# First means of the second graph layer placed between the eigenvectors' last products, without the wait for the dense experts' last residuals

### Which function is being tuned?

```python
x = x + _L0_gnn_ref(_layernorm(x), adj, ...)
x = x + _L0_ffn_ref(_layernorm(x), ...)      # 32 experts, computed densely, relu at the end
x = x + _L1_gnn_ref(_layernorm(x), adj, ...) # U of eigh: U @ (relu((U.T @ f) @ W1 + b1) @ W2 + b2)
x = x + _L1_ffn_ref(_layernorm(x), ...)      # 8 experts, two for each token
```

### Which lines change?

The two last requests of the eigenvectors write banks 2 and 3 of PSUM in place of 0 and 1. The means of the first group's tile 0 are issued between these requests, those of tile 1 behind them. TensorE no longer waits for the experts' last bank; its wait and VectorE's for `f0 out` move to step 1 of the graph layer. The wait for UU on TensorE goes. ScalarE waits for the last residual (`room`) ahead of its first squares.

```diff
@@ VectorE
             ask_pe(v.tensor_scalar(ZZ[:, 0, :], y, s(16), 2.0, ALU.mult, ALU.mult))
-            ask_pe(v.tensor_copy(ZZ[:, 1, :], PS[0:NODES, 0, 0:NODES]))
-            ch(v.tensor_copy(UU[:, :, :], PS[0:NODES, 1, 0:2 * NODES].rearrange("p (a b) -> p a b", a=2)))
+            ask_pe(v.tensor_copy(ZZ[:, 1, :], PS[0:NODES, 2, 0:NODES]))
+            ch(v.tensor_copy(UU[:, :, :], PS[0:NODES, 3, 0:2 * NODES].rearrange("p (a b) -> p a b", a=2)))
             v.nop().then_inc(mixes_ready, 1)
...
-            dve.wait_ge(S["f0", "out"], 1)
             small.restart()
             for step in range(GROUPS1 + 2):
                 g, h, d = step, step - 1, step - 2
+                if step == 1:
+                    dve.wait_ge(S["f0", "out"], 1)
@@ ScalarE
+            act.wait_ge(S["f0", "room"], GROUP + NT)
             for step in range(GROUPS1 + 1):
@@ TensorE
-            pe.wait_ge(S["f0", "bank"], GROUP + NT)
+            def means(g, tiles=range(G1)):
+                for u in tiles:
+                    mm(PS[:, u, :], mean_w[:, :], X[:, tok(g * G1 + u)], start=True, stop=True).then_inc(S["g1", "mean"], 1)
+
             asked()
-            mm(PS[0:NODES, 0, 0:NODES], ZZ[:, 0, :], I64, start=True, stop=True).then_inc(eig_pe, 1)
+            mm(PS[0:NODES, 2, 0:NODES], ZZ[:, 0, :], I64, start=True, stop=True).then_inc(eig_pe, 1)
+            means(0, (0,))
             asked()
-            mm(PS[0:NODES, 1, 0:NODES], QT[:, :], ZZ[:, 1, :], start=True, stop=True)
-            mm(PS[0:NODES, 1, NODES:2 * NODES], ZZ[:, 1, :], QT[:, :], start=True, stop=True).then_inc(eig_pe, 1)
-
-            pe.wait_ge(S["f0", "out"], 1)
-            pe.wait_ge(mixes_ready, 1)
+            mm(PS[0:NODES, 3, 0:NODES], QT[:, :], ZZ[:, 1, :], start=True, stop=True)
+            mm(PS[0:NODES, 3, NODES:2 * NODES], ZZ[:, 1, :], QT[:, :], start=True, stop=True).then_inc(eig_pe, 1)
+            means(0, (1,))
...
-                if g < GROUPS1:
-                    for u in range(G1):
-                        mm(PS[:, u, :], mean_w[:, :], X[:, tok(g * G1 + u)], start=True, stop=True).then_inc(S["g1", "mean"], 1)
+                if step == 1:
+                    pe.wait_ge(S["f0", "out"], 1)
+                if 0 < g < GROUPS1:
+                    means(g)
```

### Where does the old version spend its time?

One profiled execution on the slowest core, in us unless ns is written; L12 is line 12 of the kernel. 1 busy time (PEld: TensorE's weight loads), 2 busy tenths in 40 slices (PEclk: granted clock), 3 DMA queues, 4 the chain that ended last, 5 costly groups with the idle time before them and its releaser, 6 DMA issues.

```text
span 1572.1 us, 20858 instructions
## 1 busy us (share of the span) xinstructions
PE 1266.0 (81%) x4794; PEld 788.3 (50%) x4794; DVE 1195.6 (76%) x6237; ACT 663.2 (42%) x1364; POOL 361.7 (23%) x392
## 2 busy tenths in 40 slices
PE   4767766898877888797999999998888249999970
PEld 3656653343444333476333333337777237778850
DVE  7888887988888789644999997873666627777764
ACT  2333323744454443321333333323444138888850
POOL 1000000000000003313600000010677725665560
PEclk8555556999999888888999999998889669999995
DMA  9339920000000000000400000000111147877749
GB/s 352 100 117 352 354 73 0 0 0 1 1 0 0 1 1 0 1 0 27 189 1 0 0 0 0 1 0 3 44 54 54 54 143 242 257 251 245 258 153 324
DMA packets 82056, 143.65 MB, mean 91 GB/s; under 512 B 17184, under 2 KB 58176, under 8 KB 80928
## 3 DMA queue, kind: packets, MB, share of 16 engines
q1 hardware_dynamic: 73312, 124.59, 23.9%
q0 software_dynamic: 8640, 17.97, 3.2%
HBM read 75.39 MB, written 67.07 MB: 91 GB/s over the span
## 4 chain that ended last, share of the span: by engine, by line
PE 60%; DVE 24%; POOL 5%; ACT 4%; issue 4%; DMA 2%; SPq 1%; ACTq 0%; POOLq 0%; DVEq 0%
PE PS L1799 8%; PE PS L1789 7%; PE PS L1736 6%; PE PS L1729 6%; PE PS L1892 4%; POOL slots L558 4%; PE PS L1893 4%; PE PS L1894 4%; PE PS L1791 3%; PE PS L1827 2%; PE PS L1672 2%; PE PS L1837 2%; PE PS L1768 1%; ACT SQ L1495 1%; PE PS L1613 1%
## 5 line engine op out<-in xcount | busy, mean ns | idle before, releaser
L1729 PE MATMUL PS<-Hh,WL 128*128 x504 | 213.6, 574 | 40.2 <-ACT CX L1495 20.5
L1729 PEld LDWEIGHTS PS<-Hh,WL 128*128 128x128 f32 x504 | 100.3, 202 | 147.7 <-issue 134.2
L520 POOL TENSOR_TENSOR X<-X,Hh 128x512 f32<-128x512 f32 x16 | 26.1, 1668 | 631.5 <-DVE Hh L1026 631.5
L565 POOL DMA_INDIRECT shares_out<-NXT,SEND x142 | 142.7, 1005 | 119.5 <-DVE NXT L1398 75.8
L1532 ACT ACTIVATE CX<-PS,B 128x512 f32<-128x512 f32 x128 | 87.3, 686 | 189.0 <-PE PS L1791 188.9
L1736 PE MATMUL PS<-NX,WL 128*128 128x512 f32 (+1 forms) x288 | 123.5, 575 | 29.1 <-DVE NX L1026 29.1
L558 POOL DMA_INDIRECT slots<-XROW,SLOT x128 | 123.4, 964 | 87.2 <-DVE SLOT L1275 46.5
L1799 PE MATMUL PS<-CX,W 128*128 128x512 f32 x256 | 141.9, 641 | 0.0
L1418 DVE TENSOR_TENSOR HIDL<-NX,HIDH 128x512 fp32r<-128x512 f32 (+1 forms) x156 | 98.9, 639 | 50.3 <-ACT NX L1591 50.1
L1789 PE MATMUL PS<-Hh,W 128*128 (+1 forms) x256 | 133.2, 602 | 1.2 <-ACT WL L1513 0.9
L1590 ACT ACTIVATE HIDH<-PS,BT 128x512 fp32r<-128x512 f32 (+1 forms) x156 | 101.6, 651 | 37.8 <-PE PS L1894 30.4
(11 more groups left out here) (495 smaller groups left out, 2996.0 us busy)
## 6 DMA issues: line engine op xcount, KB each, us to landing
slots<-LG SPq DMA_DIRECT2D x30, 1188.0 KB, 15.5
W1T<-wsplit SPq DMA_DIRECT2D x39, 512.0 KB
W2T<-wsplit SPq DMA_DIRECT2D x39, 512.0 KB, 4.2
XR<-slots SPq DMA_DIRECT2D x32, 264.0 KB
XROW<-shares_out SPq DMA_DIRECT2D x16, 512.0 KB, 7.9
X<-xT SPq DMA_DIRECT2D x4, 1024.0 KB, 9.6
W<-f1w SPq DMA_DIRECT2D x2, 2048.0 KB, 12.3
wsplit<-W1T SPq DMA_DIRECT2D x8, 512.0 KB, 2.7
```

Of the source, the lines that this page charges most:

```text
L565: g.indirect_dma_start(shares_out, bass.IndirectOffsetOnAxis(ap=SEND[:, k % SENDS, q:q + 1], axis=0), BACK[:, k % 2, q * P:(q + 1) * P], N ...
L1729: ins = mm(wide(PS[:, 4 * u + k, :], p), WIH[:, p - 1, k, :], window(p, i, u, t), start=True, stop=(t == 0))
```

### How long did it take before?

| | |
|---|---|
| time, median of 3 runs | 1574.49 us (1574.31 to 1575.48) |
| the profiled execution: its time, its span | 1573.91 us, 1572.1 us |
| PE busy | 1266.0 us (81%), 4794 instructions |
| DVE busy | 1195.6 us (76%) |
| ACT busy | 663.2 us (42%) |
| POOL busy | 361.7 us (23%) |
| chain that ended last, by engine | PE 60%, DVE 24%, POOL 5%, ACT 4%, issue 4%, DMA 2% |

### What was predicted before the run?

It took the chain through TensorE, idle behind the experts, then group steps and scatters, as the bound. 3 us of waiting plus 2.9 at full clock, less about 1.2, gave 4.7 earlier and 1570.1 us, between 1568.0 and 1573.0.

### Did it help?

The kernel needs nearly the same time, 0.28% less.

| | before | after |
|---|---|---|
| time, median of 6 runs each | 1574.40 us (1573.75 to 1575.48) | 1569.41 us (1566.12 to 1577.35) |
| ratio, 95% interval | | 0.9972 (0.9959 to 0.9985) |
| the profiled execution: its time, its span | 1573.91, 1572.1 us | 1570.23, 1568.5 us |
| PE busy | 1266.0 us | 1262.0 us |
| DVE, ACT, POOL busy | 1195.6, 663.2, 361.7 us | 1194.1, 663.4, 359.5 us |

The kernel is faster by 0.28%, with an interval of 0.15 to 0.41%. PE's 4 us of busy time less are not the change's: a second profile of the same kernel has 1265.5 us.

A forecast was written before the change was run, and what follows sets the result against it.

The forecast's parts named there:

- TensorE idle on the chain, means some 3 us late: Between the experts' end (1058.80 us) and the graph layer's first means (1061.83), TensorE idles on the chain.
- The means and first products at the full clock, variances 4.7 us sooner: First group's means and W1 products: 2.9 us saved at full clock, variances end near 1065.5 us, 4.7 earlier.
- The alternative that I priced: First group's means and W1 products: the clock halves all the same, variances near 1067.7 us, a gain of 2.5.
- About 1.2 us of it lost to the products and VectorE's order: Experts' end to first variances: eigenvector products and VectorE's order cost about 1.2 us of the gain.
- An earlier start of that group should pass through to the last stage almost whole: First group through group steps and GpSimd's scatters: the 4.7 us earlier start reaches the last stage almost whole.
- another pattern of the clock: Behind the first group: only this or a new stall could eat the gain; in the last stage, time near 1577.5.
- The scatters run back to back: GpSimd's scatters: first wait 44.8 us, three later waits only 1.7 in all, so they follow the first group's slots.
- The sum: Whole kernel: 1570.1 us, between 1568.0 and 1573.0; chance 0.72 for faster by over 0.2%.

The follow-up runs named there:

- the four experiments: Changed kernel with both tiles' means behind the products, 0.9975; with the means' wait put back, 1.0014; unaltered again, 0.9978; kernel before with extra matmuls, 0.9998.

### Why the prediction came out right in its time and wrong in one of its steps

The main cause of the measured outcome is the wait that was taken away: the first means stood 3.0 us behind the experts' end, held up by the experts' last relu, the last residual and the filling of five small tables, which the first two tiles' means don't need; in this time TensorE did only three small products. Two kernels, both with the means behind these products, differ in this wait alone: without it the ratio to the time of before was 0.9975 (0.9956 to 0.9994), with it 1.0014 (1.0001 to 1.0027), and with it every section up to the last scatter had its old length. Without it, the last scatter comes 2.9 to 3.0 us sooner behind the experts' end (209.55, 209.62 and 209.59 us in three profiles, 212.56 before).

**TensorE idle on the chain, means some 3 us late.** Right. The trace after has no GpSimd on this stretch, and the means start 0.26 us behind the experts' end in place of 3.03.

**The means and first products at the full clock, variances 4.7 us sooner.** Right, to a tenth of a us: 6.73 us behind the experts in place of 11.42, and 6.72 in a second profile. The granted clock was 1.00 in the stretch that had 0.50. The alternative that I priced, a gain of only 2.5 because the clock halves anyway, did not come. That the clock halved for want of work in this stretch is shown too: with the wait left in and extra matmuls, whose output nobody reads, in its idle time, the means took 1.72 us and not 3.78. "TensorE: Matmul & The Clock Gate" of the Trainium skill, section "Part 1: The HAM clock gate", says that the throttled state is the default and activity releases it. This pair of profiles agrees: with the extra work the granted clock was 1.00 in the means, without it 0.50.

**About 1.2 us of it lost to the products and VectorE's order.** Right in size: 3.0 of waiting, 1.9 on the means and 0.9 on W1's products make 5.8, and 4.69 were gained, so 1.1 were lost. But the order around the products, half of the change's name, is worth nothing: with both tiles' means behind the products the variances ended 6.58 us behind the experts, 0.14 sooner than with the means around them.

**"An earlier start of that group should pass through to the last stage almost whole."** This step failed: the 4.7 us at the first variances should have reached the scatters nearly whole. The prediction named "another pattern of the clock" as what could eat the gain and gave it no price. Of 4.7 us, 2.9 reached the first scatter. The other 1.8 went because the clock halved further on: in group 1, the transposes and W2's products on the chain took 4.07 us where they had taken 2.45, which is 1.6 of it. In the kernel before the halving of that group fell on the mixing, which ran beside ScalarE's squares and off the chain. The second profile of the changed kernel shows the same 38.1 us from the variances to the first scatter. The kernel of before with the extra matmuls shows it most plainly: 2.7 us sooner at the variances, nothing at the first scatter (47.76 us behind the experts, 47.69 before), because mixing and W2's products of group 0 took 1.1 us more and W2's products of group 1 took 1.6 more. What the full clock saved at the first means, group 0 and group 1 paid back. In the changed kernel, extra matmuls in the idle stretch ahead of group 1's transposes moved the halving once more: 1.6 us sooner at the first scatter, none at the last (209.72 us). With such matmuls in three idle stretches of groups 0 and 1 the gain stayed, 3.2 us at the last scatter. What decides where the clock falls next stays open.

**The scatters run back to back.** Right for this change: 164.7 us from first to last, 164.9 before. It has little room, though: where the first scatter came 1.6 us sooner still, with the one idle stretch filled, they took 166.6 us.

**The sum.** I forecast 1570.1 us, 4.4 below the time of before. Measured were 1569.41 us in six runs, with a ratio of 0.9972 (0.9959 to 0.9985), and 1572.56 us in twelve more, with 0.9978 (0.9962 to 0.9995). Both intervals hold the 2.9 us of the traces (a ratio of 0.9982) as well as 4.4 to 4.7 (0.9970 to 0.9972). So the times can't show that more than the wait was gained. The span of the profiled execution was 3.6 us shorter than that of before, but 1.2 of these lie ahead of the change, where its experts ended at 1057.60 us and not at 1058.80; in a second profile they ended at 1059.07. The term that was over-sized is the 2.9 us for means and products at the full clock: they were saved where they were forecast, and 1.8 of them were gone by the first scatter. That the time came out within 0.7 us all the same is luck: the runs of one kernel scatter by 9 to 12 us, and the twelve later ones have a median 2.8 us below that of the kernel before beside them (1575.32 us).

What stays open besides: why the last stage took some 4 us longer in the two profiles with later stretches filled. They were taken on another chip than the four experiments ahead of them, and the ratios measured there speak against the fillings as the cause.

### What carries over to other kernels?

Price an idle stretch by the wait itself; count what the clock gives back behind it only where it is seen to last, since the next group can pay for it. Look for waits that guard more than their consumer needs: here a signal of "all tiles done and all tables filled" held back the first two tiles. Compare traces at several landmarks, counted from the last common event (here the experts' end), since runs differ ahead of the change by a microsecond and more.

### What did the runs show of the hardware?

The clock halved in or behind idle stretches of TensorE as short as 1.2 to 1.8 us, and in the same places in two profiles of the same kernel. Not every such stretch was followed by it: behind the same 1.41 us ahead of group 1's mixing, the sixteen products took 3.35 us in the kernel before and 2.02 in the changed one. Sixteen products of W2 took 3.27 us with the clock halved for nearly all of them and 1.95 at the full one. Filling one such stretch moved the halving to a later group; with three filled together the gain lasted up to the last scatter.

The same kernel's times scattered by 0.6% (1572.61 to 1582.06 us for the kernel before, 35 runs), twice the effect that was sought (0.28%). The section from the experts' end to the last scatter repeated within 0.07 us in two profiles of the changed kernel. For a change this small, the trace's landmarks settled what the medians could not.
